# The last held tile of each round as 128 row transfers on SyncE, and the stores of results on ScalarE

## The diff under test

In rounds 1 to 11 the last of the 64 tiles is no longer gathered. SyncE loads the 128 row numbers of that tile into a table of one partition, and in the round before, after each group that it has counted, reads 8 of them into registers and issues 8 transfers of one row each. These tiles have four places of their own behind the ring, used in turn, and the table that tells TensorE where a tile lies is made accordingly, with five more VectorE operations on one partition near the start of the kernel. The stores of results go from SyncE's program to ScalarE's: the 22 rows after the second of the four one-hot steps of a lap, the two others after the fourth. SyncE's loop over rounds is unrolled.

```diff
...
+BY_ROWS = 4
+ROWS_AT_ONCE = P // HELD_GROUPS
...
+            dve.tensor_scalar(tile_row_i[:], tile_row_i[:], (HELD - 1).bit_length(), None,
+                              ALU.logical_shift_right).then_inc(mean_steered, 1)
+            dve.wait_ge(mean_steered, 7)
+            dve.tensor_scalar(tile_row_i[:], tile_row_i[:], BY_ROWS - 1, None, ALU.bitwise_and).then_inc(mean_steered, 1)
+            dve.tensor_scalar(is_last_held[:], steer_mean[:, :, 0:GS], float(HELD - 1), None,
+                              ALU.is_equal).then_inc(mean_steered, 1)
+            dve.wait_ge(mean_steered, 9)
+            dve.tensor_tensor(tile_rounds, tile_rounds, is_last_held[:], ALU.mult).then_inc(mean_steered, 1)
+            dve.wait_ge(mean_steered, 10)
+            dve.tensor_tensor(steer_mean[:, :, 0:GS], steer_mean[:, :, 0:GS], tile_rounds, ALU.add).then_inc(mean_steered, 1)
...
-        def held_in_group(r, g):
-
-            return GS - TILES_PAD + TILES + 1 if isinstance(r, int) and r == ROUNDS and g == GS - 1 else GS
+        def gathered_in_group(r, g):
+
+            if isinstance(r, int) and r == ROUNDS and g == GS - 1:
+                return GS - TILES_PAD + TILES + 1
+            return GS - 1 if g == HELD_GROUPS - 1 and not (isinstance(r, int) and r == 0) else GS
+
+        def gathered_till(r, g):
+
+            if g == HELD_GROUPS - 1:
+                return 16 * (GS - 1) * r + 16 * GS
+            return 16 * GS * r + 16 * gathered_in_group(r, g)
...
                 sp.dma_start(stage[:, u, :], e.src_tiles[:, bass.ds(first_tile + (r * RING_UNITS + u) * UNIT, UNIT)]
                              ).then_inc(e.staged[u], 16)
+            def load_row_src(r):
+                tile = first_tile + ((r + 1) * HELD - 1)
+                sp.dma_start(e.row_src[:, r % 2, :], e.src_tiles[:, bass.ds(tile, 1)].rearrange("p o -> o p"),
+                             allow_slow_non_contiguous=True).then_inc(row_src_in[r % 2], 16)
+
+            def load_rows(r, g):
+
+                if g == 0:
+                    sp.wait_ge(row_src_in[r % 2], 16 * ((r + 1) // 2))
+                    if r >= BY_ROWS:
+                        sp.wait_ge(summed, (r - BY_ROWS + 1) * HELD + WINS - 1)
+                at = (HELD - 1 + r % BY_ROWS) * F
+                sp.reg_load(src_regs, e.row_src[:, r % 2, g * ROWS_AT_ONCE:(g + 1) * ROWS_AT_ONCE])
+                for k in range(ROWS_AT_ONCE):
+                    p = g * ROWS_AT_ONCE + k
+                    src = sp.snap(src_regs[k], min_val=0, max_val=N_NODES - 1)
+                    sp.dma_start(r_buf[p:p + 1, at:at + F], e.x1_rows[bass.ds(src, 1), :]).then_inc(single_rows_in[r % 2], 16)
+                if g == HELD_GROUPS - 1 and r + 2 < ROUNDS:
+                    load_row_src(r + 2)
+
             def count_landed(r, u):
                 for g in range(u * GS, (u + 1) * GS):
-                    sp.wait_ge(rows_in[g], 16 * GS * r + 16 * held_in_group(r, g))
+                    sp.wait_ge(rows_in[g], gathered_till(r, g))
+                    if g == HELD_GROUPS - 1 and r > 0:
+                        sp.wait_ge(single_rows_in[r % 2], 16 * P * ((r + 1) // 2))
                     sp.sem_inc(landed, 1)
-
-            def store_rest(k, b):
-
-                sp.wait_ge(res_made, k + 1)
-                sp.reg_load(out_regs[b], out_entry(k))
-                win = sp.snap(out_regs[b][0], min_val=0, max_val=WINS - 1)
-                rest = sp.snap(out_regs[b][1], min_val=0, max_val=(WINS - 1) * P)
-                sp.dma_start(e.out[bass.ds(rest, P - LAST_WIN), :], region(win)[LAST_WIN:P, :]).then_inc(rest_out[b], 16)
-
-            def store(turn, b):
-
-                sp.wait_ge(rest_out[b], 16 * (turn + 1))
-                win = sp.snap(out_regs[b][0], min_val=0, max_val=WINS - 1)
-                for lo, hi in ((0, 96), (96, LAST_WIN)):
-                    sp.dma_start(e.out[bass.ds(win * P + lo, hi - lo), :], region(win)[lo:hi, :]).then_inc(res_out, 16)
+                    if r + 1 < ROUNDS:
+                        load_rows(r + 1, g)
             def unit(r, u, first):
                 count_landed(r, u)
-                if first >= STORE_AFTER:
-                    store_rest(r * RING_UNITS + u - STORE_AFTER, (u - STORE_AFTER) % 2)
-                if first > STORE_AFTER:
-                    store(r * (RING_UNITS // 2) + (u - STORE_AFTER - 1) // 2, (u - STORE_AFTER - 1) % 2)
-
-            for r in range(2):
+
+            sp.wait_ge(e.x1_out, 16 * PAIRS)
+            load_row_src(1)
+            load_row_src(2)
+            for r in range(ROUNDS - 1):
                 for u in range(RING_UNITS):
                     unit(r, u, r * RING_UNITS + u)
-                    load_stage(r + 1, u)
-            with sp.Fori(2, ROUNDS - 1) as r:
-                for u in range(RING_UNITS):
-                    unit(r, u, UNITS)
                     load_stage(r + 1, u)
             for u in range(RING_UNITS):
                 unit(ROUNDS - 1, u, UNITS)
                 if u == 0:
                     load_stage(ROUNDS, 0)
             unit(ROUNDS, 0, UNITS)
-            for k in range(UNITS - STORE_AFTER, WINS - 1):
-                store_rest(k, k % 2)
-                store((k - 1) // 2, (k - 1) % 2)
-            store((WINS - 2) // 2, (WINS - 2) % 2)
-            store_rest(WINS - 1, (WINS - 1) % 2)
-            store((WINS - 1) // 2, (WINS - 1) % 2)
             sp.wait_ge(res_out, 32 * WINS)
         @block.gpsimd
...
-                    for j in range(held_in_group(r, g)):
+                    for j in range(gathered_in_group(r, u * GS + g)):
...
+            out_regs = [act.alloc_register("out_win"), act.alloc_register("out_rest")]
+
+            def store(k):
+
+                act.wait_ge(res_made, k + 1)
+                act.reg_load(out_regs, out_entry(k))
+                win = act.snap(out_regs[0], min_val=0, max_val=WINS - 1)
+                rest = act.snap(out_regs[1], min_val=0, max_val=(WINS - 1) * P)
+                act.dma_start(e.out[bass.ds(rest, P - LAST_WIN), :], region(win)[LAST_WIN:P, :]).then_inc(rest_out, 16)
+
+            def store_rows(k):
+
+                act.wait_ge(rest_out, 16 * (k + 1))
+                win = act.snap(out_regs[0], min_val=0, max_val=WINS - 1)
+                for lo, hi in ((0, 96), (96, LAST_WIN)):
+                    act.dma_start(e.out[bass.ds(win * P + lo, hi - lo), :], region(win)[lo:hi, :]).then_inc(res_out, 16)
...
                 make_hot(at * RING + 1, 1)
                 if out:
                     take_mean(at - BEHIND)
+                if ends:
+                    store(at - BEHIND - 1)
                 make_hot(at * RING + 2, 2)
                 if out:
                     copy_turned(at - BEHIND)
                 make_hot(at * RING + 3, 3)
+                if ends:
+                    store_rows(at - BEHIND - 1)
             act.wait_ge(e.table_in, 48)
             mean_laps(act, lap)
             take_mean(WINS - 1)
             copy_turned(WINS - 1)
             root(WINS - 2)
+            store(WINS - 2)
+            store_rows(WINS - 2)
             root(WINS - 1)
+            store(WINS - 1)
+            store_rows(WINS - 1)
         @block.vector
         def _(dve):
...
-                    at = pe.snap(regs[j], min_val=0, max_val=HELD - 1)
+                    at = pe.snap(regs[j], min_val=0, max_val=HELD + BY_ROWS - 2)
...
```

More of the change, by code:

```diff
@@ L168, in build @@
         e.neg_loc = e.sb("neg_loc", [P, SLOTS_TAB], F32, top)
-        e.mean_table = e.sb("mean_table", [QUAD + 1, MEAN_TABLE], I32, top)
+        e.mean_table = e.sb("mean_table", [2 * QUAD + 1, MEAN_TABLE], I32, top)
+        e.row_src = e.mean_table[2 * QUAD:2 * QUAD + 1, 0:2 * P].rearrange("o (b p) -> o b p", p=P)
         e.r_stage = e.sb("r_stage", [P, RING_UNITS, UNIT], I32, top)
@@ L272, in front @@
         tile_row_i = e.sb("tile_row_i", [1, SLOTS_TAB], I32, ctx)
+        is_last_held = e.sb("is_last_held", [1, SLOT_GROUPS, GS], I32, ctx)
         mean_table = e.sb("mean_table_made", [1, MEAN_TABLE], I32, ctx)
@@ L513, in _ @@
             chunk(4)
-            sp.wait_ge(mean_steered, 6)
+            sp.wait_ge(mean_steered, 11)
             sp.wait_ge(out_listed, 8)
@@ L703, in _ @@
             tiles = tile_row_i[:].rearrange("p (n j) -> p n j", j=GS)[:, 0:SLOT_GROUPS]
+            tile_rounds = tile_row_i[:].rearrange("p (n j) -> p n j", j=GS)[:, 0:SLOT_GROUPS]
             steer_mean = mean_table[:, 0:OUT_AT].rearrange("p (n k) -> p n k", k=GS + 1)
@@ L1635, in edge_mean @@
     with ExitStack() as ctx:
-        r_buf = e.sb("r_buf", [P, HELD * F], F32, ctx)
+        r_buf = e.sb("r_buf", [P, (HELD + BY_ROWS - 1) * F], F32, ctx)
         beside = e.nodes[:].rearrange("p (w a) -> p w a", a=NW)[:, :, F:F + P]
@@ L1648, in edge_mean @@
         landed = e.sem("r_landed")
+        single_rows_in = [e.sem("single_rows_in0"), e.sem("single_rows_in1")]
+        row_src_in = [e.sem("row_src_in0"), e.sem("row_src_in1")]
         cleared = e.sem("r_cleared")
```

(4 more changed lines are left out.)

## The program it belongs to

```python
msgs = entity_emb[src_idx]
agg = jax.ops.segment_sum(msgs, dst_idx, num_segments=num_triangles)
counts = jax.ops.segment_sum(jnp.ones((src_idx.shape[0],)), dst_idx, num_segments=num_triangles)
agg = jnp.where(counts[:, None] > 0, agg / jnp.maximum(counts, 1.0)[:, None], agg)
tri_out = jax.nn.relu(agg @ W.T + b)
...
x = _layernorm(x + _L1_gnn_ref(x, edge_index, 6250, L1_gnn_W, L1_gnn_b), axis=-1)
```

## Where the time went without the edit

| | |
|---|---|
| time, median of 3 runs | 2586.71 us (2585.0 to 2587.95) |
| profiled execution: time, span | 2588.17 us, 2586.5 us |
| PE busy | 2095.5 us (81%) |
| DVE busy | 1767.6 us (68%) |
| ACT busy | 1406.2 us (54%) |
| POOL busy | 1600.8 us (62%) |
| mean granted clock of PE, as a share | 0.913 |

### One profiled run, no edit

One profiled execution on the slowest core, in us unless ns is written; L12 is line 12 of the kernel. 1 busy time (PEld: TensorE's weight loads), 2 busy tenths in 40 slices (PEclk: granted clock), 3 DMA queues, 4 the chain that ended last, 5 costly groups with the idle time before them and its releaser, 6 DMA issues. The chain is left out here.

```text
span 2586.5 us, 53121 instructions
## 1 busy us (share of the span) xinstructions
PE 2095.5 (81%) x10343; PEld 1511.7 (58%) x10344; DVE 1767.6 (68%) x3834; ACT 1406.2 (54%) x3610; POOL 1600.8 (62%) x1691
## 2 busy tenths in 40 slices
PE   9989999989989998998999995566676666656665
PEld 4566666656656666666888884444454444444443
DVE  5488888878888888886899995344444444444444
ACT  3556666666666666665555553444444444444443
POOL 2257777777777777771111114777777777777775
PEclk9999999999999999999999997888778778787788
DMA  7757777777777777772011112333333333333333
GB/s 222 234 174 244 241 240 242 242 237 239 240 239 235 245 239 237 238 239 81 29 41 34 39 40 70 107 107 113 111 111 111 112 111 111 110 110 113 111 111 91
DMA packets 167981, 400.94 MB, mean 155 GB/s; under 512 B 38844, under 2 KB 73643, under 8 KB 167791
## 3 DMA queue, kind: packets, MB, share of 16 engines
q0 software_dynamic: 106288, 327.65, 42.3%
q1 hardware_dynamic: 61503, 71.00, 8.8%
HBM read 370.08 MB, written 28.45 MB: 154 GB/s over the span
## 5 line engine op out<-in xcount | busy, mean ns | idle before, releaser
L1168 POOL DMA_INDIRECT kv<-kv_rows,stage x830 | 788.5, 950 | 327.9 <-issue 249.6
L1773 POOL DMA_INDIRECT r_buf<-x_rows,r_stage x783 | 746.4, 953 | 242.0 <-issue 221.9
L1920 PE MATMUL ps_mean<-r_buf,nodes 128*128 x1664 | 561.2, 496 | 384.6 <-SPq L1714 295.4
L1920 PEld LDWEIGHTS ps_mean<-r_buf,nodes 128*128 128x128 f32 x1664 | 389.1, 245 | 539.5 <-issue 474.1
L1855 DVE TENSOR_TENSOR nodes<-nodes,ps_mean 128x256 f32 x832 | 350.5, 421 | 491.7 <-PE ps_mean L1920 390.8
L1536 PE MATMUL ps_sum<-kv,hot_m 128*128 128x265 f32 x1664 | 526.2, 410 | 41.4 <-DVE ps_sum L1407 41.1
L1226 ACT ACTIVATE nodes<-ps_sum x832 | 327.5, 394 | 329.7 <-PE ps_sum L1536 223.2
L1797 ACT ACTIVATE nodes<-iota_f,neg_loc 128x128 f32<-128x128 f32 x832 | 264.7, 389 | 313.0 <-PE ps_mean L1920 308.2
L1520 PE MATMUL ps_q<-nodes,hot_t 128*128 x2496 | 370.2, 280 | 32.2 <-issue 22.7
L1520 PEld LDWEIGHTS ps_q<-nodes,hot_t 128*128 128x128 bf16 x2496 | 239.8, 96 | 191.5 <-issue 105.1
L1314 DVE TENSOR_TENSOR kv<-kv,ps_q 128x512 f32<-128x512 f32 x416 | 273.7, 679 | 102.2 <-PE ps_q L1520 99.7
(11 more groups left out here) (271 smaller groups left out, 2301.3 us busy)
## 6 DMA issues: line engine op xcount, KB each, us to landing
loc_all<-loc_rows SPq DMA_DIRECT2D x52, 512.0 KB, 5.5
kv<-kv_rows,stage POOLq DMA_INDIRECT x830
r_buf<-x_rows,r_stage POOLq DMA_INDIRECT x783, 2.7
kv_rows<-nodes SPq DMA_DIRECT2D x9, 1280.0 KB, 5.8
x_all<-in_x SPq DMA_DIRECT2D x24, 256.0 KB, 2.7
x_rows<-x_all POOLq DMA_DIRECT2D x24, 256.0 KB, 2.5
nodes<-in_xT SPq DMA_DIRECT2D x16, 320.0 KB, 7.3
out<-nodes SPq DMA_DIRECT2D x49, 96.0 KB
```

What stands on the lines that cost most here:

```text
L1168: pool.indirect_dma_start(out=kv[:, place(par, g), j, 0:2 * F], out_offset=None, in_=e.kv_rows[:, :], in_offset=bass.IndirectOffsetOnAxis( ...
L1773: pool.indirect_dma_start(out=r_buf[:, at * F:(at + 1) * F], out_offset=None, in_=e.x1_rows[:, :], in_offset=bass.IndirectOffsetOnAxis(ap= ...
L1920: pe.matmul(ps_sum[:, g % 2, j, :], hot[:, g % 2, j, :], r_buf[:, bass.ds(at * F, F)], start=True, stop=True).then_inc(summed, 1)
```

## Measured

Faster: a run takes 0.54% less time than it did.

With the change the kernel takes 2572.43 us (median of 5 runs, 2571.61 to 2573.02), against 2585.0 us for the kernel before (median of 5 runs, 2583.57 to 2587.95). The ratio is 0.9946, with a 95% interval of 0.9935 to 0.9958: it is faster by 0.5%, 12.6 us by the medians.

A forecast was written before the change was run, and what follows sets the result against it. The prediction took GpSimd's gathers to bound the mean stage. Its terms, 11 gathers fewer and a longer tail, summed as 2586.7 - 13.8 + 1.7 = 2574.6 us; it predicted 2574.5 us, range 2569 to 2625.

The forecast's parts named there:

- The prediction's term for this: Mean stage: removing 11 gathers at about 1.25 us each takes 13.8 us off GpSimd's path.
- the prediction's sum: Whole kernel: 2586.7 - 13.8 + 1.7 = 2574.6 us.
- The tail: Kernel's end: ScalarE waits for a store's landing before taking the last root, adding 1 to 2 us.
- The condition: Mean stage: SyncE issues 8 row transfers per group in 4.5 us, within about 4.9 us, so they stay off the path.
- the 12 slots: Ring in the mean stage: freed early by 12 slots, it takes up a small SyncE lag first.
- ScalarE's stores: ScalarE in the mean stage: the three issues fall into its waits for sums.
- The way to the other side: SyncE becomes slowest at 5.7 us a group, about 2680 us; the chance given for slower overall was 0.27.
- The price of 0.6 us for a row: SyncE's row transfers: loading eight row numbers and separate addresses might make each row cost 0.6 us.

## Review

### Why the prediction was right, and where a step was off

The main cause is the 11 gathers that left GpSimd. The gathers bound the mean stage: GpSimd starts one every 1.25 us and waited at most 0.3 us at a time for anything else, before and after. With the stores moved and all 783 gathers kept, the kernel took 2584.31 us, as before (2584.42 us), and its gathers took 981.0 us from the first start to the last; with 772 they took 967.4 us. The prediction's term for this was 11 x 1.25 = 13.8 us, and the difference is 13.6 us. Less the 1.9 us by which the tail grew, that leaves 11.7 us; the medians of the runs give 12.6 us, and the prediction's sum gave 12.1 us.

The gathers alone do not bring it: the stores had to leave SyncE too. With the rows fetched by SyncE and the stores left there as well, the kernel took 2584.33 us, no gain at all.

The tail was forecast to grow by 1 to 2 us, 1.7 us in the sum, because ScalarE has to wait for the landing of one store before it can take the last root. It grew by 1.9 us in the trace (20.7 to 22.6 us from the last gather's end to the end of the span). The size is right and the step is there, but it is not the whole: the late root is 1.3 us of it. The last product on the gathered tiles also ended 1.9 us later behind the last gather (9.5 us after its start, 7.5 us before), and the steps around the root are 1.3 us shorter. That these two nearly cancel is luck.

The condition was that SyncE keeps up: estimated at 4.5 us for a group of eight rows, against 4.9 us of gathers. In the trace SyncE was occupied for 4.4 us of each 4.9. One row follows the other after 0.42 us, where 0.45 had been put, and this is near in part by luck as well: the estimate came from issues of 0.34 to 0.43 us, while the issue of one row takes 0.23 us and some 0.19 us pass between two of them. The row transfers cost next to nothing: with those of rounds 4 to 11 left out, the ratio to the kernel before was 0.9945 (0.9928 to 0.9962), against 0.9946 with them, and the gathers took 967.2 us from first to last, against 967.4 us.

The step that was mis-sized is what happens if SyncE falls behind. The prediction let a small lag be taken up by the 12 slots of the ring that come free early, and by the last round. That is true of GpSimd, and not of the end of the kernel. With the stores left on SyncE, it needed 5.1 us for a group and ended its rows 31 us late; the gathers ended at the same time as in the changed kernel (2547.0 and 2547.3 us), but TensorE was behind by then and made up only 18 of the 31 us. So a lag of 0.2 us for a group, 4%, is enough to lose the gain, and the margin is 0.5 us. The 12 slots are also too few to be what kept GpSimd free: 31 us are 25 gathers. By the kernel's code 12 is the distance at the start only. GpSimd waits for a count of slots, and each of the 48 boundaries between windows adds a slot (832 slots for 783 tiles), so the distance grows to some 60 by the end.

The prediction also counted ScalarE's stores as work that falls into its waits. Moving them is what makes room on SyncE (0.7 us a group, 5.1 less 4.4), but they were not without effect on ScalarE's other work: TensorE waited 110.9 us for one-hot matrices, where it was 17.8 us before and 49.7 us with the rows on SyncE and the stores put back there. The gathers did not feel it.

The way to the other side, in which SyncE becomes the slowest, exists: with twelve issues in place of eight a group took 7.5 us and the kernel 3080.25 us. The price of 0.6 us for a row, which the prediction put there and took from no row of the trace, is not what a row costs when both its source and its place are one run of 1 KB (0.23 us to issue, 0.42 us from one to the next).

The Trainium skill, page "DMA: Bandwidth & Descriptors", section "Issuing engines are not separate DMA queues", says that transfers issued by ScalarE, SyncE or GpSimd run on the same 16 DMA engines, and that issuing from several of them only saves the sequencer's time to initiate them, "which is usually small relative to the DMA itself". This case agrees that the sequencer's time is what is saved: the stores moved to ScalarE give nothing by themselves (ratio 1.0003), and take 0.7 us a group from SyncE. That time is not small here: one issue of a row is short (0.23 us), but eight of them and the work around them fill 4.4 of the 4.9 us of a group, and the 0.7 us decide between 2584.33 and 2572.43 us.

### What to carry to other kernels

When one engine's issue of gathers sets the pace (1.25 us each, no waits), a share of them can go to an idle sequencer as single rows; here 128 rows cost that sequencer 54 us (128 x 0.42) to save GpSimd 1.25 us, which pays only because that sequencer had waited for most of its time before (490.0 of 600 us). Sum the work of the receiving sequencer for one period, with register loads and waits, and make room on it first: two moves that bring nothing one by one (ratios 1.0003 and 0.9997) brought 0.5% together. An engine that counts landings for another is on the path as soon as it falls behind, even where the ring hides its lag from the producer: here a lag of 31 us left the last gather where it was and cost 12.5 us at the end.

### What the runs showed that was not expected

In the kernel with twelve issues for a group, a transfer of the same row, 1 KB, took 0.61 us to issue when its place was two runs of 512 bytes in two windows' gaps, against 0.23 to 0.25 us when it was one run. With what lies between two issues it is 0.83 us (2129.99 to 2130.82 us) against 0.42 us, so four more issues for a group cost 4 x 0.83 = 3.3 us, and not the 1.7 us (4 x 0.42) that were expected. The place, its shape and the way its source was cut into two pieces differed; which of them made it dearer was not tried.

In that kernel the mean granted clock was 0.66 from 1600 to 3000 us, against 0.80 from 1600 to 2500 us of the kernel after; both are means over stretches at the two levels, 1.2 and 2.4 GHz. The median time of a matmul on r_buf was 634 ns, against 380 ns, with the same shortest (379 and 378 ns) and longest (791 and 792 ns). TensorE waited 687.1 us for SyncE's count there, against 201.6 us, and was busy for 717.48 of 1400 us, against 563.00 of 900 us: it also ran slower between its waits.
